# Head rows spread by DMA instead of by matmul, a shorter prologue, and masks split between two engines

**Profile.** The page is one execution under the profiler, slowest core; times in us unless marked ns, Lnnn a source line. Parts: engine busy times, 40 slices in busy tenths (PEclk is TensorE's granted clock), DMA queues, the critical chain, the costliest instruction groups (busy, mean ns, idle before and its releaser), DMA issues.

```text
span 1864.7 us, 41404 instructions
## 1 busy us (share of the span) xinstructions
PE 1550.4 (83%) x14701; PEld 874.3 (47%) x14701; DVE 1318.2 (71%) x2515; ACT 1302.3 (70%) x2726; POOL 1147.5 (62%) x1543
## 2 busy tenths in 40 slices
PE   2799999999999843246888999999999999989864
PEld 1355555655565422123334455545555455544453
DVE  4456666766676445446899998999999999997431
ACT  1466777677767635555778888888888888885552
POOL 0232433243324313658788898999999999986364
PEclk9899999999999955556999999999999999998986
DMA  3000000000000015333333333333343333331100
GB/s 98 1 3 3 3 3 3 3 4 3 3 3 4 2 45 232 142 102 106 120 119 117 120 119 112 108 115 106 114 118 106 117 106 110 111 97 50 32 17 12
DMA packets 85562, 129.90 MB, mean 70 GB/s; under 512 B 21616, under 2 KB 57072, under 8 KB 84848
## 3 DMA queue, kind: packets, MB, share of 16 engines
q1 hardware_dynamic: 85360, 127.24, 21.2%
HBM read 105.18 MB, written 22.02 MB: 68 GB/s over the span
## 4 chain that ended last, share of the span: by engine, by line
PE 24%; POOL 16%; ACT 6%; issue 6%; DVE 4%; DMA 1%; SPq 0%; POOLq 0%; ACTq 0%; DVEq 0%
POOL x_all L2321 5%; PE banks L1521 4%; PE banks L464 4%; POOL dA L2338 3%; PE banks L1595 3%; PE banks L1597 2%; PE banks L1615 2%; ACT banks L1827 2%; POOL hin L2327 2%; POOL rstd L2269 1%; PE banks L1601 1%; PE banks L1730 1%; PE banks L1568 1%; DVE mxn L2169 1%; ACT pT L1953 1%
## 5 line engine op out<-in xcount | busy, mean ns | idle before, releaser
L2111 DVE TENSOR_TENSOR_SCAN banks<-banks,x_all 128x512 f32<-128x512 f32 x256 | 307.0, 1217 | 17.2 <-POOL x_all L2321 8.4
L2321 POOL TENSOR_TENSOR x_all<-bc,ug 128x1024 f32<-128x1024 f32 x128 | 301.0, 2358 | 12.1 <-DVE banks L2111 11.9
L1102 DVE TENSOR_REDUCE mxn<-banks 128x4 bf16<-128x1024 f32 (+1 forms) x192 | 228.2, 1220 | 41.5 <-PE banks L676 25.6
L1827 ACT ACTIVATE banks<-step,aneg 128x255 f32<-128x255 f32 x512 | 221.2, 466 | 0.4
L2338 POOL TENSOR_TENSOR dA<-x_all 128x512 f32<-128x512 f32 x128 | 165.8, 1295 | 35.2 <-PE banks L1521 22.8
L2120 DVE TENSOR_TENSOR x_all<-banks,bc 128x512 f32<-128x512 f32 x256 | 171.0, 680 | 14.6 <-POOL dA L2338 7.2
L1187 POOL TENSOR_SCALAR_AFFINE_SELECT bc<-bc 128x512 f32<-128x512 f32 x128 | 81.6, 637 | 160.8 <-ACT bc L965 159.4
L1953 ACT ACTIVATE pT<-banks 128x1024 f32<-128x1024 f32 x128 | 130.5, 1021 | 65.3 <-PE banks L1601 63.6
L2169 DVE TENSOR_REDUCE mxn<-banks 128x4 bf16<-128x1024 f32 x128 | 153.2, 1219 | 18.1 <-PE banks L1574 15.9
L1521 PE MATMUL banks<-dA,weights 128*128 128x512 f32 x256 | 147.9, 662 | 10.3 <-POOL dA L2338 10.3
L1187 POOL TENSOR_SCALAR_AFFINE_SELECT pT<-pT 128x512 f32<-128x512 f32 x128 | 80.7, 639 | 99.0 <-ACT pT L965 97.7
(11 more groups left out here) (324 smaller groups left out, 4009.9 us busy)
## 6 DMA issues: line engine op xcount, KB each, us to landing
bc<-bc_dram SPq DMA_DIRECT2D x128, 512.0 KB, 4.0
qks<-rows_dram SPq DMA_DIRECT2D x192, 64.0 KB, 2.3
h_dram<-bc SPq DMA_DIRECT2D x16, 384.0 KB, 2.4
hin<-h_dram SPq DMA_DIRECT2D x16, 384.0 KB, 4.6
weights<-in_pack_dram SPq DMA_DIRECT2D x1, 4105.0 KB, 13.7
mask_dram<-biases SPq DMA_DIRECT2D x16, 256.0 KB, 2.6
biases<-mask_dram SPq DMA_DIRECT2D x16, 256.0 KB, 2.8
rows_dram<-hl SPq DMA_DIRECT2D x16, 256.0 KB, 2.0
```

What stands on the lines that cost most here:

```text
L1102: done(reduce_(rows[:, :, at:at + n], double(u).rearrange("p j (g s) -> p j g s", g=n), AX_X, ALU.max, negate=True), evac, u)
L1827: last = act(states(u)[:, n, 1:S], step[b % 2][:, e, 1:S], ACT.Exp, scale=aneg[:, at:at + 1])
L2111: nc.vector.tensor_tensor_scan(h, h, bx[:, g % 2, 512 * e:512 * e + 512], 0.0, ALU.mult, ALU.add).then_inc(scan_done, 1)
L2321: gtt(bx[:, g % 2, :].rearrange("p (e n s) -> p e n s", e=2, n=2), bc[:, g % SLOTS, 0:2, :].unsqueeze(1).broadcast_to([128, 2, 2, S]), ug[ ...
```

**Timings so far.**

| | us |
|---|---|
| median of three runs | 1869.57 |
| the profiled execution | 1866.45 |
| its span | 1864.7 |
| TensorE busy (PE) | 1550.4 (83%) |
| VectorE busy (DVE) | 1318.2 (71%) |
| ScalarE busy (ACT) | 1302.3 (70%) |
| GpSimd busy (POOL) | 1147.5 (62%) |
| first matmul of the first stage at | 31.66 |
| start of the whole-tensor scale after the first stage at | 693.19 |
| first load of the third stage issued at | 786.99 |

**Computes.**

```python
x = _layernorm(x + _L0_attn_ref(x, ...))     # causal attention, 16 heads of 8, twice: q, then q from a convolution
x = _layernorm(x + _L0_xattn_ref(x, ctx, ...))
x = _layernorm(x + _L0_ffn_ref(x, ...))      # fake-quantised: scale from max|x| over the WHOLE tensor
x = _layernorm(x + _L1_attn_ref(x, ...))     # Mamba scan
x = _layernorm(x + _L1_xattn_ref(x, ctx, masks, ...))
x = _layernorm(x + _L1_ffn_ref(x, ...))

def _causal_attn(q, k, v):
    scores = einsum('bthd,bshd->bhts', q, k) / sqrt(8)
    return einsum('bhts,bshd->bthd', softmax(where(tril, scores, -inf)), v)

def _act_fake_quant(x, clip):
    scale = sigmoid(clip) * max(abs(x)) / 127
    return clip(round(x / scale), -128, 127) * scale
def _weight_fake_quant(w):
    scale = max(abs(w), axis=1, keepdims=True) / 127
    return clip(round(w / scale), -128, 127) * scale
```

**Modification.**

1. Prologue: it waits for 48 instead of 64 counts, that is, for the part of the weight pack that the first stage reads, for the first two batch elements of x and for the bf16 constants. The rest comes under another semaphore. The quantising of the feed-forward weights moves to VectorE's queue in steps 8 to 11 of the first stage, their transposes and copies into the block that works out the scale after the first stage; the load of the second weight pack then waits for those transposes.
2. First stage: `spreads` and `rows_of_heads` are gone. The parts are stored to DRAM by one DMA (keys and queries together, the convolved queries, the cross queries) and come back by four strided loads per tensor. The step table has another order, with up to 8 steps from the first to the last unit of a batch element (5 before), and the maxima of x follow at a lag of 11 steps instead of 31.
3. Second stage: the second half of each mask goes from ScalarE to GpSimd; ScalarE's rounding of a later element moves behind the SiLUs.
4. Third stage: the same units in another order; all lags but that of the down projection are one larger, and SyncE's loads and stores stand in another order.

```diff
-                sp.dma_start(w1[:, 0:N1], pack1).then_inc(loaded, 16)
+                xv = x.rearrange("b (k p) c -> p (b k) c", p=128)
+                sp.dma_start(w1[:, 0:NA], pack1[:, 0:NA]).then_inc(loaded, 16)
+                sp.dma_start(x_all[:, 0:4, :], xv[:, 0:4, :]).then_inc(loaded, 16)
                 sp.dma_start(wb[:, :], packb).then_inc(loaded, 16)
-                sp.dma_start(wh[:, :], packh).then_inc(loaded, 16)
-                sp.dma_start(x_all[:, :, :], x.rearrange("b (k p) c -> p (b k) c", p=128)).then_inc(loaded, 16)
-                sp.wait_ge(loaded, 64)
+                sp.dma_start(x_all[:, 4:2 * B, :], xv[:, 4:2 * B, :]).then_inc(rest_loaded, 16)
+                sp.dma_start(w1[:, NA:N1], pack1[:, NA:N1]).then_inc(rest_loaded, 16)
+                sp.wait_ge(loaded, 48)
...
-                def spreads(b, name, source, parts, t, half):
-                    u = UA[name, b]
-                    taken(pe, b, source)
-                    wait_free(pe, u)
-                    for k, g in enumerate(half):
-                        for low in (0, 1):
-                            last = mm(bank(u)[:, S * k:S * k + S], spread[:, t, low, g, :], parts(b)[:, low, :],
-                                      start=(low == 0), stop=(low == 1))
-                    done(last, filled, u)
...
                     if i == 0:
-                        taken(pe, b, *{"a": ("q0", "q1", "k0", "k1"), "b": ("s0", "s1")}[t])
+                        if t == "a":
+                            pe.wait_ge(q_loaded[b % 2], 64 * (b // 2 + 1))
+                            pe.wait_ge(k_loaded[b % 3], 64 * (b // 3 + 1))
+                        else:
+                            pe.wait_ge(conv_loaded[b % 2], 64 * (b // 2 + 1))
...
-                def rows_of_heads(b, name, dst, half, reader, copies):
-                    u = UA[name, b]
-                    kept(eng, b, reader, copies)
-                    wait_filled(eng, u)
-                    done(act(dst(b)[:, half[0]:half[0] + 2, :], three(bank(u), 2), ACT.Identity), evac, u)
...
+                def spread(source, dst, first, sem):
+                    for r in range(4):
+                        sp.dma_start(dst[r:128:4, :, :], source(first(r)).rearrange("(g e) s -> e g s", g=G)).then_inc(sem, 16)
+
+                def store_queries_keys(b):
+                    taken(sp, b, "qc", "kv")
+                    sp.dma_start(rows_dram[b, :, 0:4 * S], hl[b % 2][:, :, :, :].rearrange("p t l s -> p (t l s)")
+                                 ).then_inc(qk_stored, 16)
+                    sp.wait_ge(qk_stored, 16 * (b + 1))
+
+                def load_queries(b):
+                    kept(sp, b, "ap7", 2)
+                    spread(lambda at: part(b, at), qs[b % 2], lambda r: r // 2, q_loaded[b % 2])
...
+                    on(b2, load_queries)
+                    on(b5, store_cross)
+                    on(b5, load_cross)
+                    on(b3, load_context)
+                    on(b3, store_convolved)
+                    on(b3, load_convolved)
+                    on(b1, store_queries_keys)
+                    on(b1, load_keys)
...
                     if k == 0:
+                        for turn in (0, 1, 2):
+                            wait_filled(sp, (turn, 0, [], 0))
                         sp.dma_start(w1[:, 128:N2], pack2[:, 128:N2]).then_inc(pack2_loaded, 16)
...
-                    for half, made in enumerate(products):
-                        eng.wait_ge(mask_made[half], b + 1)
-                        last = act(biases[k][:, half, :, :], made[:, :, :], ACT.Identity, bias=hidden[:, 0:1], scale=PADNEG)
-                        last.then_inc(mask_used[half], 1)
-                    eng.wait_ge(mask_used[1], b + 1)
-                    eng.nop().then_inc(mask_ready[k], 1)
+                    eng.wait_ge(mask_made[0], b + 1)
+                    act(biases[k][:, 0, :, :], products[0][:, :, :], ACT.Identity, bias=hidden[:, 0:1], scale=PADNEG
+                        ).then_inc(mask_used[0], 1)
...
-                    last.then_inc(mask_made[1], 1)
+                    settle(last)
+                    if b >= 2:
+                        eng.wait_ge(mask_stored[b % 2], 16 * (b // 2))
+                    settle(gts(biases[b % 2][:, 1, :, :], products[1][:, :, :], -1.0, PADNEG, ALU.add, ALU.mult))
+                    eng.nop().then_inc(mask_made[1], 1)
```

More of the change, by code:

```diff
@@ L328, in program @@
         conv_done = sem("conv_done")
+        qk_stored = sem("qk_stored")
+        conv_stored = sem("conv_stored")
+        xq_stored = sem("xq_stored")
+        q_loaded = sems2("q_loaded")
+        k_loaded = [sem(f"k_loaded{k}") for k in range(3)]
+        conv_loaded = sems2("conv_loaded")
+        xq_loaded = sems2("xq_loaded")
         pv_done = sem("pv_done")
@@ L532, in _ @@
                         nc.vector.memset(vc[lane][64 * half:64 * half + 64, :, :, half, DH:DH + 1], 1.0)
+                eng.wait_ge(loaded, 48)
+                for k in range(1, G):
+                    tt(c1("xk")[:, 0:128], c1("xk")[:, 0:128], c1("xk")[:, 128 * k:128 * k + 128], ALU.add)
+                    settle(tt(c1("xv")[:, 0:DH], c1("xv")[:, 0:DH], c1("xv")[:, DH * k:DH * k + DH], ALU.add))
                 reduce_(bks[:, :], c1("bxk"), AX_X, ALU.add)
                 reduce_(bvs[:, :], c1("bxv").rearrange("p (g e) -> p e g", g=G), AX_X, ALU.add)
[L537 to L566, removed]
+                eng.wait_ge(w_step, 2)
                 settle(ts(sig[:, :], sig[:, :], 1.0, None, ALU.add))
@@ L569, in _ @@
                 ts(sig[:, :], sig[:, :], 1.0 / QMAX, None, ALU.mult)
[L571 to L589, removed]
-                done(last, filled, (2, 0))
-                done(mm(bank((4, 0))[:, 0:128], ones, dsc[:, :], start=True, stop=True), filled, (4, 0))
         barrier()
@@ L902, in _ @@
-                    on(b1, maxima, "b", 3)
-                    on(b3, cross_values)
-                    on(b0, pairs, "a", 3)
-                    on(b1, maxima, "b", 4)
-                    on(b2, transpose_x2)
-                    on(b0, values, "a", 0)
+                    b0, b1, b2, b3, b4, b5, b6, b7, b8, b9, b10, b11 = (s - lag for lag in range(12))
+                    on(b6, cross_project)
+                    on(b1, maxima, "a", 1)
+                    on(b2, values, "a", 2)
+                    on(b3, negmax, "b")
@@ new lines, in _ @@
+                    on(b1, maxima, "a", 2)
+                    on(b4, cross_projections)
+                    on(b2, values, "a", 3)
+                    on(b3, pairs, "b", 0)
+                    on(b3, pairs, "b", 1)
+                    on(b5, cross_values)
+                    on(b2, outputs, "a", 0)
+                    on(b3, pairs, "b", 2)
+                    on(b2, outputs, "a", 1)
+                    on(b3, pairs, "b", 3)
+                    on(b1, maxima, "a", 3)
+                    on(b3, values, "b", 0)
@@ new lines, in _ @@
+                    on(b1, maxima, "a", 4)
+                    on(b3, pairs, "b", 4)
+                    on(b2, transpose_outputs, "a")
+                    on(b3, pairs, "b", 5)
+                    on(b3, values, "b", 1)
+                    on(b3, pairs, "b", 6)
+                    on(b0, transpose_x)
+                    on(b1, maxima, "a", 5)
+                    on(b2, convolved)
+                    on(b3, pairs, "b", 7)
+                    on(b1, negmax, "a")
+                    on(b0, queries)
@@ new lines, in _ @@
+                    on(b5, cross_outputs)
+                    on(b0, keys_values)
+                    on(b4, cross_maxima, 0)
+                    on(b1, pairs, "a", 0)
+                    on(b3, values, "b", 2)
+                    on(b3, values, "b", 3)
+                    on(b1, pairs, "a", 1)
+                    on(b1, pairs, "a", 2)
+                    on(b3, outputs, "b", 0)
+                    on(b3, outputs, "b", 1)
+                    on(b1, pairs, "a", 3)
+                    on(b4, cross_maxima, 1)
@@ new lines, in _ @@
+                    on(b1, values, "a", 0)
+                    on(b1, pairs, "a", 4)
+                    on(b2, maxima, "b", 0)
+                    on(b3, transpose_outputs, "b")
+                    on(b4, cross_negmax)
+                    on(b2, maxima, "b", 1)
+                    on(b1, values, "a", 1)
+                    on(b3, project)
+                    on(b1, pairs, "a", 5)
+                    on(b2, maxima, "b", 2)
+                    on(b5, cross_transpose_outputs)
+                    on(b4, cross_pairs, 0)
@@ L909, in _ @@
+                    on(b2, maxima, "b", 3)
+                    on(b1, pairs, "a", 6)
+                    on(b2, maxima, "b", 4)
+                    on(b1, pairs, "a", 7)
+                    on(b2, maxima, "b", 5)
+                    on(b4, cross_pairs, 1)
+                    on(b0, maxima, "a", 0)
+                    on(b3, transpose_x2)
             @block.scalar
@@ new lines, in _ @@
```

(239 more changed lines are left out.)

533 lines of the change are left out of this document (154 added, 379 removed), and 42 rows, old and new, of tables (STEP, STEP_A).

**Predicted.** The prediction took TensorE to bound the first stage and summed 1870 - 46 (first stage) - 19 (prologue) + 10 (second stage) - 5 (third stage) = 1810 us. It put the time between 1770 and 1845, 8 times in 10.

**Effect.** New time over old: 0.9664, so faster.

The changed kernel takes 1805.49 us (median of four runs, 1797.85 to 1812.76) where the one before takes 1869.3: a ratio of 0.9664, 95% interval 0.9623 to 0.9705, 64 us less. The profiled execution takes 1809.52 us with a span of 1807.8.

A forecast was written before the change was run, and what follows sets the result against it.

The forecast's parts named there:

- the 7 of an estimate: First stage: each of three detours through DRAM (store, wait, loads) estimated at 7 us against 2 before.
- VectorE's "slack": Weight quantising, the largest part of 15 us in the prologue, moves into VectorE's idle time; prologue gains 19 us.
- the way to the other side: First stage: in-order SyncE makes TensorE wait 6 us in 16 steps, third stage loses 20: about 1880 us; slower 0.05.

**Why the prediction was right, and where it was wrong.**

The main cause of the outcome: the first stage is bound by TensorE, and 512 of its matmuls went. A batch element takes 33.50 us in its steady stretch instead of 37.26, which makes 56 us over 15 steps. The stage took 661.5 us before and 602.1 when the loads needed no store; the round trip through DRAM takes 28 of these 59 us back, so that 31 remain (630.2 us; 634.0 in a second trace of the same kernel). The prologue gives 20 us, the other two stages 6 in the traces; no run tried these alone. With the old first stage put back whole the kernel took 1851.2 us instead of 1805.5; 16 of these 46 us are the weight quantising, which got in the way of the old order.

1. *The 67 us of spreading matmuls come off nearly whole, as TensorE is the bound.* Right in the steady stretch: 3.76 us a step of the 4.4 that these matmuls were busy for. (The 67 us are of 488 of the 512 matmuls, from 45 to 650 us and not from the steady stretch alone; with 32 for each batch element that is 4.4 us.)
2. *The round trips and a longer drain cost 25 us, maxima no longer at the stage's end give 4 back, 46 us gained.* This step missed: the stage gained 31. The mechanism was there, at the places named, but it was mis-sized: the round trips alone cost 28 us (630.2 us for the stage, against 602.1 with loads that needed no store), and the drain 7 more. A round trip took 8.9 us at the first element, not the 7 of an estimate that named no measurement, since eight strided loads alone take 5.2 us to issue on one queue. The trace of the kernel before had this price already: its third stage makes the same detour, and eight such loads took 5.13 us to issue there. And it did not stay at the ends: 7 us were lost in the twelve steps in between, half of them in one step, where TensorE waited 0.7 us for loads and its clock then fell to its lower level for some 7 us. The clock was not in the sum at all: of the 28 us, 8 are matmuls that ran slower, most of them in the fill (51.1 us busy, against 46.5 for the same 488 with loads that needed no store). The Trainium skill ("TensorE: Matmul & The Clock Gate", Part 1) has it that "the default state is throttled, and activity releases the throttle". The first matmuls agree with it: four 128x256 products of one line took 2.07 us at 12.69 us and 1.10 at 65.27. With loads that needed no store the drain was still 130.5 us instead of 123.2: these are the 7 us that are not the round trip's.
3. *The prologue gains 19 us.* 20.1. But it is free only in the new order. With the old first stage put back, the quantising that had moved into VectorE's "slack" made four steps 16.3 us longer in all (9.6 us of it TensorE waiting for VectorE's maxima), though VectorE had been busy only 332 of 510 us, 65%, in the kernel before; in the new order the same four steps were 5.3 us longer than four of 33.50. Slack by share of busy time was not slack at that place of the queue. The prediction did not see this, and it came out right because the order was changed along with it.
4. *The second stage loses 10 us, as GpSimd becomes the bound with a 1.9 us operation for each mask.* This step missed. The operation took 0.62 us; GpSimd was busy 3.1 us for each mask and came every 3.54 us instead of 4.10, and the scale and second stage were 1.8 us shorter. In those steps it was not GpSimd that had no gaps, busy 24.76 of 28.32 us, but VectorE with 27.77. The price had been scaled from a 128x768 operation of 2.85 us of the same name, in place and in f32 with a scalar read from a tile; the new one has two immediate scalars, does other arithmetic and writes bf16 to another tile. The scalars are not the reason, since the same 128x768 form with two immediate ones takes 2.79 us. Which of the other differences makes it three times faster by the column was not measured.
5. *The third stage gains 5 us, unsure to 20.* 3.7 in the profile. The same code took 1060.8 to 1073.8 us in the five other traces that have it, against 1077.7 in the one trace of the kernel before: 4 to 17 us less. No run changed this order alone, and what decides between 4 and 17 stays open.
6. *The time ends above 1869 if TensorE waits 6 us in each step for in-order stores and loads.* It did not in the new order. With the same DMA loads in the old order it did, 7.6 us a step, and the kernel took 2022.9 us: the way to the other side was real, and the order found for these latencies is what closed it.

The total, 1810 predicted and 1805.5 measured, is nearer than its terms deserve, and that is luck: 15 us too much in the first stage and 12 too little in the second cancelled out.

**What to carry to other kernels.**

Work that moves from a bound engine to DMA pays nearly its full size only in the steady stretch: count one round trip for each link of the chain at the fill and at the drain, with the time to issue the loads, and allow for matmuls at TensorE's lower clock after such waits (8 of the 28 us here). Such a move has to come with an order in which every load is wanted later than it lands: here the same move in the old order left the kernel 153 us above the one before, and in the new one it helped it to 64 us below. And whether an engine has room for more work is a question of the place in its queue, not of its share of busy time.

**What the runs showed of the hardware.**

- Eight strided loads of 64 KB (512 B runs to every fourth partition) took SyncE 5.16 us to issue, 0.65 us each, where the plain store ahead of them took 0.33; loads of this kind land 2.4 us after issue (median).
- In both traces of the changed kernel, TensorE's granted clock fell to 0.50 at the same wait, 0.67 and 0.78 us long, in an otherwise busy stretch and stayed there for some 7 us; the step was 3.7 us longer. Two longer waits of the same kind in the first trace, 0.89 and 0.85 us, left it at 1.00, and one of 1.23 us in the second was followed by 10 us at 0.50. What decides between them stays open.
- GpSimd's operation of one tensor with two immediate scalars, 128x512 from f32 to bf16, took 0.62 us; its operation of the same name on 128x768 in f32 in place took 2.85 us with a scalar from a tile and 2.79 us with two immediate ones.
- The changed kernel's first four runs spread over 15 us, and the mean granted clock of these four goes with them: 0.918 in the shortest (1797.85 us), 0.901 in the longest (1812.76). The runs of before beside them lay within 3 us, but within 12 in a later set, so the spread is not the changed kernel's alone. Only two of its longer runs have a trace, and both have the long step; whether the shorter ones have it stays open.
